# Second layer of a Performer and mixture-of-experts network: a new order of VectorE's instructions within a slot

## The chip, the cores and the metric

The kernel runs on one core of a Trainium2 chip. The metric is the time of one execution on the device, in microseconds; before the change the median of 3 runs is 2103.97 (2103.58 to 2104.86).

## The reference

Two layers, each attention plus a mixture of experts on the same normalised input. The change touches only the second. It works on 8192 tokens of 128 values, in float32:

```python
xn = _layernorm(x, axis=-1)
x = x + _L1_attn_ref(xn, ...) + _L1_ffn_ref(xn, ...)

# attention: random features of queries and keys (16 heads of 8 values, 64 features)
comb = einsum('bhnd,md->bhnm', dn, proj) - norm_sq
comb = comb - jnp.max(comb, axis=-1, keepdims=True)
features = jnp.exp(comb) / math.sqrt(m) + EPS
kv = einsum('bhnm,bhnv->bhmv', k_p, v)
out = einsum('bhnm,bhmv->bhnv', q_p, kv) / (normalizer + EPS)
return out @ proj_w.T + proj_b

# experts: two cycles j, each on the result of the one before
gate = xf @ router_W[j] + router_b[j]
_, ids = jax.lax.top_k(gate + gate_bias[j], 2)            # 2 of 6 experts
weights = softmax(where(sel, gate, -inf))
h = xf @ Wup[e] + bup[e];  h = silu(h @ Wg[e] + bg[e]) * h;  out_e = h @ Wdown[e] + bdown[e]
y = xf + sum_e weights[e] * out_e + two shared experts of the same form
xf = y * rsqrt(mean(y * y) + EPS) * norm_w[j]
```

## The kernel before

The first layer (norm, choice of expert, attention, experts) ends at about 960 us of the span; `second_block` (L1256) does the second. It takes the tokens in groups of 4 tiles of 128. Two groups go side by side, and each passes through two expert cycles; one group in one cycle is a **run**. There are 64 tiles, 16 groups and so 32 runs, in the order group A cycle 1, group B cycle 1, A cycle 2, B cycle 2. `run.cyc` is 0 or 1. Half of a group's attention (2 of its 4 tiles) is done in each of its runs.

A run has 8 steps, `x` = 0 to 7: the two shared experts (`NS` = 2) and the six others. Time is cut into **slots** `k` = 0 to 7, and 8 slots make a **window**. Every engine has its own function `slot(k, prev, run, nxt, far)`, written out by hand, which says in which order that engine works in the slot; semaphores alone tie the engines together. `run` has its expert steps in the window, `prev` is being finished (slots 0 to 4), `nxt` is being prepared. The engines lag each other: TensorE in slot `k` computes the up and gate products of step `k` (L134 to L136) and the down product of step `k - 2` (`down_step`, L2029), VectorE handles step `k - 1` (`behind`). For a step VectorE does:

- the gated product L1659: gate product plus bias, times the up product. Its inputs are one tile in PSUM and one in SBUF.
- silu: L1665 for a shared expert (writes the tile that `down_step` reads), L1669 for another. Both inputs are in SBUF.
- `weigh`, L1674, for the six others: times the routing weight, which SP has spread over the partitions by a DMA (`s_wide_w`, L1580). Three buffers hold these weights, so the last DMAs of a run wait until a `weigh` has freed a buffer; the one for expert 5 waits for the `weigh` that VectorE does in slot 5.

Beside the steps VectorE does, by slot: in 0, 1, 2 and 4 one `feature` each (maximum over the features, L1694, and subtraction, L1696, both from the PSUM tile `s_ps_c` that TensorE's `comb`, L1943, fills in the same slot); in 0 the routing weights (L1651, L1653) and the attention's `normalise` (L1726, L1728, L1730) for `prev`; in 1 `gather` (L1679), which takes the sum of all down products out of PSUM and so frees it for `down_step` of the next run; in 2 and 3, where the next run is a first cycle, `moments` (L1746, L1750) and `norm` (L1755) of its tokens; in 3 `finish` (L1739) and `rms_norm` (L1686); in 5 `values` (L1710) and `lower_rows` (L1704) of the next run; in 6 the mask of the keys' sums (L1717) and `logits` (L1626); in 7 the `router` (L1638 to L1646). Below, a window is **light** where `nxt` is a second cycle and **heavy** where it is a first one and so has `moments` and `norm`.

Three chains run through other engines. ScalarE copies the keys' and queries' upper halves (`s_kq_hi`, L1846), VectorE computes the rest (`s_kq_lo`, L1704); SP writes both to DRAM (L1553, L1556), waits for them and reads them back as `s_rows` in three DMAs (L1562); TensorE's first `comb` of the next window needs all three. POOL adds the variances' epsilon and raises to the power -1/2 (L1443, L1445), then the same for the root mean square (L1528, L1530), which `rms_norm` waits for. POOL also computes the lower half of the turned tokens (`s_x_lo`, L1453) in slot 5. SP's queue is in order: all `s_wide_w` DMAs of a run stand ahead of `s_kq_hi`, `s_kq_lo` and `s_rows` of the next.

An instruction that reads what the one ahead of it on VectorE wrote waits for a semaphore that this one raises; `Chain.link` is an instruction with such a wait for its successor, `Chain.step` one without.

## Time and profile before

| | |
|---|---|
| median of 3 runs | 2103.97 us |
| the profiled execution's own time | 2104.69 us |
| its span, first to last instruction | 2102.4 us |
| VectorE (DVE) busy | 1759.3 us, 84%, 3794 instructions |
| TensorE (PE) busy | 1788.6 us, 85%, 12976 instructions |
| ScalarE (ACT) busy | 1155.3 us, 55% |
| GpSimd (POOL) busy | 572.8 us, 27% |
| granted TensorE clock, mean | 0.963 |

Start and duration in the rows below are in us; a row with x2 merges two instructions in a row, and its duration reaches from the start of the first to the end of the last. In brackets stands the idle time before the instruction and what ended it. The busy time of an engine in a stretch counts overlapping instructions once. DMA instructions on SP's queue (SPq) show the time in which they are issued, not the transfer; "to landing" is from issue to the last byte.

### The profile page before, as it was taken

To read this page: it belongs to the slowest core of one execution; us is meant where nothing else is said; L and a number is where in the kernel's file an instruction comes from. 1 tells how busy PE (TensorE), PEld (TensorE's weight loads), DVE (VectorE), ACT (ScalarE), POOL (GpSimd) and SP (SyncE) were. 2 spreads that over 40 slices of the span, in tenths; PEclk is the share of its full clock that TensorE was granted. 3 is DMA by queue.
4 is the path that set the end of the run, shared out by engine and by line. 5 is a ranking of instruction groups with operands and counts; after the bars stand their busy time and mean duration, and the time that the engine had idled before them with its cause. 6 is when DMAs were issued, how large, how long until landed. Compare 5 with 4: busy or idle time off the path is not lost.

```text
span 2102.4 us, 42854 instructions
## 1 busy us (share of the span) xinstructions
PE 1788.6 (85%) x12976; PEld 1329.1 (63%) x12976; DVE 1759.3 (84%) x3794; ACT 1155.3 (55%) x1854; POOL 572.8 (27%) x803
## 2 busy tenths in 40 slices
PE   7121999999999996893999999999999999899997
PEld 6110565556555564673777777877777777677775
DVE  6565788888888884342999999999999999999997
ACT  3000455555555554340766676766767666767675
POOL 3002244544454444003113031221221211312210
PEclk9985899999999998896999999999999999999999
DMA  6101333333333330562233333333333323333322
GB/s 230 42 0 42 105 108 109 100 101 102 111 103 98 105 108 14 152 175 55 82 93 90 95 95 95 100 92 92 86 102 85 107 80 98 87 96 87 101 83 69
DMA packets 162663, 198.38 MB, mean 94 GB/s; under 512 B 18704, under 2 KB 105712, under 8 KB 162272
## 3 DMA queue, kind: packets, MB, share of 16 engines
q1 hardware_dynamic: 158368, 188.17, 30.8%
q0 software_dynamic: 4160, 8.53, 1.6%
q8 instruction: 71, 1.16, 0.2%
q14 instruction: 64, 0.52, 0.1%
HBM read 125.15 MB, written 54.53 MB: 85 GB/s over the span
## 4 chain that ended last, share of the span: by engine, by line
DVE 21%; PE 18%; issue 7%; ACT 4%; DMA 3%; POOL 1%; SPq 0%; DVEq 0%; POOLq 0%; ACTq 0%
PE s_ps_d L2029 6%; DVE s_gh L1659 5%; DVE s_gh L1669 4%; DVE s_h L1674 3%; PE s_ps_c L1943 2%; DMA s_rows<-kq_dram 2%; DVE s_fmax L1694 2%; PE s_ps_u L134 1%; ACT s_h L1811 1%; DMA kq_dram<-s_kq_hi 1%; PE s_ps_u L136 1%; PE s_ps_u L135 1%; PE s_ps_n L1975 1%; DVE s_h L1665 1%; PE s_ps_c L1934 1%
## 5 line engine op out<-in xcount | busy, mean ns | idle before, releaser
L813 DVE TENSOR_REDUCE a_mx<-a_ps_a 128x2 f32<-128x512 f32 x512 | 328.2, 682 | 74.1 <-PE a_ps_a L975 70.3
L909 ACT ACTIVATE a_ex<-a_ps_s 128x1024 f32<-128x1024 f32 x256 | 262.0, 1024 | 185.3 <-PE a_ps_s L996 182.2
L2029 PEld LDWEIGHTS s_ps_d<-pack,s_h 128*128 128x128 f32 x2048 | 255.5, 191 | 99.3 <-DVE s_h L1674 56.0
L2029 PE MATMUL s_ps_d<-pack,s_h 128*128 128x128 f32 x2048 | 281.4, 280 | 36.3 <-DVE s_h L1674 21.4
L1811 ACT ACTIVATE s_h<-s_ps_u,s_half_ub 128x512 f32<-128x512 f32 x256 | 176.1, 688 | 175.7 <-PE s_ps_u L136 175.1
L1816 ACT ACTIVATE s_th<-s_ps_g,s_half_b 128x512 f32<-128x512 f32 x256 | 175.1, 684 | 69.7 <-PE s_ps_g L136 43.6
L975 PE MATMUL a_ps_a<-a_kz,a_qs 128*128 128x512 f32 x512 | 186.8, 430 | 23.0 <-DMA a_kz<-a_ks 12.6
L996 PE MATMUL a_ps_s<-a_qm,a_kz 128*128 128x256 f32 x1024 | 191.6, 309 | 0.0
L1659 DVE SCALAR_TENSOR_TENSOR s_gh<-s_ps_g,s_gate_b,s_h 128x512 f32<-128x512 f32 x256 | 190.2, 743 | 1.3 <-ACT s_h L1811 1.2
L1011 PE MATMUL a_ps_o<-a_ex,a_vs 128*32 128x256 f32 x2048 | 163.6, 391 | 3.4 <-ACT a_ex L909 1.3
L1694 DVE TENSOR_REDUCE s_fmax<-s_ps_c 128x16 f32<-128x1024 f32 x128 | 155.3, 1213 | 9.4 <-PE s_ps_c L1943 9.4
L1696 DVE TENSOR_TENSOR s_feat<-s_ps_c,s_fmax 128x1024 f32<-128x1024 f32 x128 | 156.7, 1224 | 4.4
L996 PEld LDWEIGHTS a_ps_s<-a_qm,a_kz 128*128 128x128 f32 x1024 | 142.9, 190 | 18.8 <-issue 15.6
L1669 DVE SCALAR_TENSOR_TENSOR s_gh<-s_th,s_gh 128x512 f32<-128x512 f32 x192 | 142.2, 740 | 6.5
L1674 DVE TENSOR_TENSOR s_h<-s_gh,s_wide_w 128x512 f32<-128x512 f32 x192 | 132.8, 692 | 6.5
L1822 ACT ACTIVATE s_feat<-s_feat 128x1024 f32<-128x1024 f32 x128 | 134.4, 1050 | 0.0
L975 PEld LDWEIGHTS a_ps_a<-a_kz,a_qs 128*128 128x128 f32 x512 | 89.6, 192 | 56.3 <-ACT a_full L903 18.9
L134 PE MATMUL s_ps_g<-s_x_hi,s_gate_hi 128*128 128x512 f32 x256 | 122.4, 478 | 3.0 <-DVE s_gh L1659 2.9
L134 PE MATMUL s_ps_u<-s_x_hi,s_up_hi 128*128 128x512 f32 x256 | 123.0, 481 | 0.0
L1943 PE MATMUL s_ps_c<-s_stack_p,s_rows 128*128 128x256 f32 x512 | 94.4, 307 | 21.0 <-DMA s_rows<-kq_dram 13.2
L1518 POOL TENSOR_TENSOR s_res<-x,pack 128x512 f32<-128x512 f32 x16 | 17.6, 1102 | 314.1 <-DVE s_fmax L1694 314.1
L136 PE MATMUL s_ps_u<-s_x_lo,s_up_hi 128*128 128x512 f32 x256 | 101.6, 397 | 0.0
(325 smaller groups left out, 3795.0 us busy)
## 6 DMA issues: line engine op xcount, KB each, us to landing
s_wide_w<-wide_dram SPq DMA_DIRECT2D x192, 256.0 KB, 3.5
s_rows<-kq_dram SPq DMA_DIRECT2D x96, 256.0 KB, 4.1
stack<-a_halves SPq DMA_DIRECT2D x64, 256.0 KB, 2.0
a_kz<-a_ks SPq DMA_DIRECT2D x256, 64.0 KB, 2.1
a_ks<-stack SPq DMA_DIRECT2D x96, 128.0 KB, 2.8
a_qs<-stack SPq DMA_DIRECT2D x96, 128.0 KB, 2.6
kq_dram<-s_kq_hi SPq DMA_DIRECT2D x32, 256.0 KB, 3.7
kq_dram<-s_kq_lo SPq DMA_DIRECT2D x32, 256.0 KB, 3.8
```

Source lines behind the costliest of these rows:

```text
L134: pe.matmul(out, lh, rh, start=start, stop=False)
L813: dve.tensor_reduce(mx[:, r.par, t, 4 * g + 2 * jp:4 * g + 2 * jp + 2], ps_a[place % 2][:, :].rearrange("p (h k) -> p h k", h=2), AX.X, AL ...
L909: act.activation(ex[:, u % 2], ps_s[u % 2][:, :].rearrange("p (j q) -> p j q", j=4), ACT.Exp).then_inc(exped, 1)
L975: pe.matmul(ps[:, :], qs[:, r.par, g, t * P:(t + 1) * P], kz[:, r.par, g, 2 * jp:2 * jp + 2, :], start=True, stop=True).then_inc(rows_made, 1)
L996: last = pe.matmul(ps_s[u % 2][:, j * SEQ:(j + 1) * SEQ], kz[:, b.par, g, j, kt * P:(kt + 1) * P], qm[:, g, :], start=True, stop=True)
L1659: dve.scalar_tensor_tensor(gh[:, x % 2], ps_g[x % 2][:, :], gate_b[:, x:x + 1], h[:, x % 2], ALU.add, ALU.mult).then_inc(gh_ready, 1)
L1669: dve.scalar_tensor_tensor(gh[:, x % 2], th[:, x % 2], 1.0, gh[:, x % 2], ALU.add, ALU.mult).then_inc(full_ready, 1)
L1674: dve.tensor_tensor(h2[:, x % 2], gh[:, x % 2], wide_w[:, e % WIDE, :], ALU.mult).then_inc(h2_ready, 1)
L1694: dve.tensor_reduce(fmax[:, i % 2, :], ps, AX.X, ALU.max).then_inc(f_own, 1)
L1811: act.activation(h[:, x % 2], ps_u[:, :], ACT.Identity, bias=half_ub[:, x:x + 1], scale=0.5).then_inc(h_ready, 1)
L1816: act.activation(th[:, x % 2], ps_g[x % 2][:, :], ACT.Tanh, bias=half_b[:, x:x + 1], scale=0.5).then_inc(th_ready, 1)
L2029: last = pe.matmul(ps_d[:, tiles(t)], h2[:, x % 2, tiles(t)], step(x)[4], start=x == 0 and t == 0, stop=x == STEPS - 1 and t == GROUP - 1, ...
```

## The change

VectorE's instructions of the second layer stay the same in number, kind and operands. Helpers are cut into smaller ones (`router` into `gate_sum`, `compare_lower`, `compare_upper` and `choose`; `routed` into `lead_weight` and `both_weights`; `silu` into `gated`, `silu` and `weigh`; `feature` into `feature_max` and `feature_less`; `values` and `rms_norm` by tile; `normalise` into `denominators`, `inverses` and `normalise`; `moments` into `statistics` and `moments`), and VectorE's `slot` calls them in another order. Where an instruction's predecessor in a chain no longer stands directly ahead of it, the same wait on the same semaphore is written out. The orders of the other engines and of the queues are unchanged.

```diff
-            def router(r):
-
-                own = Chain(dve, route, 9 * r.b)
+            def gate_sum(r):
+
...
+                dve.wait_ge(read[GATE], r.b + 1 + BASE)
+                dve.tensor_tensor(gb[:, :, :], g[:, :, :], wide, ALU.add).then_inc(route, 1)
...
+
+            def compare_lower(r):
+                dve.wait_ge(route, 9 * r.b + 1 + BASE)
+                dve.tensor_tensor(above[:, :, :, 0, :], other, this, ALU.is_ge).then_inc(route, 1)
+
+            def compare_upper(r):
+                dve.wait_ge(route, 9 * r.b + 1 + BASE)
+                dve.tensor_tensor(above[:, :, :, 1, :], other, this, ALU.is_gt).then_inc(route, 1)
+
+            def choose(r):
+
+                own = Chain(dve, route, 9 * r.b + 3)
                 pairs = above[:, :, :, :, :].rearrange("p t e s x -> p t (e s x)")
                 mask = lower_upper[:, :, :, :].rearrange("p e s x -> p (e s x)").unsqueeze(1).broadcast_to([P, GROUP, 2 * E1 * E1])
-                dve.wait_ge(read[GATE], r.b + 1 + BASE)
-                own.link(dve.tensor_tensor(gb[:, :, :], g[:, :, :], wide, ALU.add))
-                own.step(dve.tensor_tensor(above[:, :, :, 0, :], other, this, ALU.is_ge))
-                own.link(dve.tensor_tensor(above[:, :, :, 1, :], other, this, ALU.is_gt))
+                dve.wait_ge(route, 9 * r.b + 3 + BASE)
...
-            def routed(r):
-                own = Chain(dve, route, 9 * r.b + 8)
+            def lead_weight(r):
                 dve.wait_ge(tanh_out, r.b + 1 + BASE)
-                own.link(dve.tensor_tensor(lead[:, :, :], lead[:, :, :], top[:, :].unsqueeze(2).broadcast_to([P, GROUP, E1]), ALU.mult))
+                dve.tensor_tensor(lead[:, :, :], lead[:, :, :], top[:, :].unsqueeze(2).broadcast_to([P, GROUP, E1]),
+                                  ALU.mult).then_inc(route, 1)
+
+            def both_weights(r):
+                dve.wait_ge(route, 9 * r.b + 9 + BASE)
                 dve.wait_ge(made[WT], r.b + BASE)
                 dve.tensor_tensor(w[:, r.side, :, 0:E1], lead[:, :, :], chosen[:, :, :], ALU.add).then_inc(w_ready, 1)
 
-            def silu(r, x):
+            def gated(r, x):
 
                 dve.wait_ge(gate_made, 8 * r.b + x + 1 + BASE)
                 dve.wait_ge(h_ready, 8 * r.b + x + 1 + BASE)
                 dve.scalar_tensor_tensor(gh[:, x % 2], ps_g[x % 2][:, :], gate_b[:, x:x + 1], h[:, x % 2],
                                          ALU.add, ALU.mult).then_inc(gh_ready, 1)
+
+            def silu(r, x):
+
                 dve.wait_ge(gh_ready, 8 * r.b + x + 1 + BASE)
...
+
+            def weigh(r, x):
+
                 e = x - NS
-                dve.scalar_tensor_tensor(gh[:, x % 2], th[:, x % 2], 1.0, gh[:, x % 2],
-                                         ALU.add, ALU.mult).then_inc(full_ready, 1)
                 dve.wait_ge(full_ready, E1 * r.b + e + 1 + BASE)
                 dve.wait_ge(wide_in[e % WIDE], 32 * r.b + 16 + 16 * (e // WIDE) + BASE)
                 dve.wait_ge(down_made, 8 * r.b + x - 1 + BASE)
...
-            def rms_norm(r):
+            def rms_norm(r, which):
 
                 dve.wait_ge(rms_ready, r.b + 1 + BASE)
-                for t in range(GROUP):
+                for t in which:
                     dve.scalar_tensor_tensor(cur[:, r.side, r.cyc + 1, t, :], acc[:, r.side, t, :], rms[:, t:t + 1],
                                              weights("norm_w")[:, r.cyc, :], ALU.mult, ALU.mult).then_inc(cur_ready, 1)
...
-            def feature(r, i):
+            def feature_max(r, i):
 
                 job, _, _ = FEATURES[i]
-                ps = ps_c[:, :].rearrange("p (h m) -> p h m", m=M)
                 dve.wait_ge(c_made, CJ * r.b + job + 1 + BASE)
...
+
+            def feature_less(r, i):
+
                 dve.wait_ge(f_own, 4 * r.b + i + 1 + BASE)
...
@@ -1756,43 +1784,72 @@
                                              rstd[:, t:t + 1].broadcast_to([P, P]), ALU.subtract, ALU.mult).then_inc(xn_ready, 1)
 
             def head(r):
+                statistics(r)
                 moments(r)
                 norm(r)
-                values(r)
+                values(r, 0)
+                values(r, 1)
                 lower_rows(r)
                 logits(r)
-                router(r)
+                gate_sum(r)
+                compare_lower(r)
+                compare_upper(r)
+                choose(r)
 
             def slot(k, prev, run, nxt, far):
-                if k == 7 and nxt:
-                    router(nxt)
-                if k == 0 and run:
-                    routed(run)
                 r, x = behind(k, 1, prev, run)
                 if r:
+                    gated(r, x)
+                if k == 3 and prev:
+                    finish(prev)
+                if k == 5 and nxt:
+                    values(nxt, 0)
+                if k == 7 and nxt:
+                    gate_sum(nxt)
+                if r:
                     silu(r, x)
-                r, x = behind(k, 2, prev, run)
-                if r and x == STEPS - 1:
-                    gather(r)
+                if k == 0 and run:
+                    lead_weight(run)
+                if k == 3 and prev:
+                    rms_norm(prev, (0,))
+                if k == 5 and nxt:
+                    values(nxt, 1)
+                if k == 6:
+                    kv_mask(run)
+                if k == 7 and nxt:
+                    compare_lower(nxt)
+                if r and x >= NS:
+                    weigh(r, x)
+                if k == 0 and run:
+                    both_weights(run)
+                if k == 0 and prev:
+                    denominators(prev)
+                if k == 1 and prev:
+                    gather(prev)
+                if k == 3 and prev:
+                    rms_norm(prev, (1, 2, 3))
+                if k == 5 and nxt:
+                    lower_rows(nxt)
+                if k == 6 and nxt:
+                    logits(nxt)
+                if k == 7 and nxt:
+                    compare_upper(nxt)
+                    choose(nxt)
+                if k == 2 and nxt and nxt.cyc == 0:
+                    statistics(nxt)
+                if k == 3 and nxt and nxt.cyc == 0:
+                    norm(nxt)
+                i = {0: 0, 1: 1, 2: 2, 4: 3}.get(k) if run else None
+                if i is not None:
+                    feature_max(run, i)
+                if k == 0 and prev:
+                    inverses(prev)
+                if k == 2 and nxt and nxt.cyc == 0:
+                    moments(nxt)
+                if i is not None:
+                    feature_less(run, i)
                 if k == 0 and prev:
                     normalise(prev)
-                if k == 3 and prev:
-                    finish(prev)
-                    rms_norm(prev)
-                if nxt and nxt.cyc == 0:
-                    if k == 2:
-                        moments(nxt)
-                    if k == 3:
-                        norm(nxt)
-                if k == 5 and nxt:
-                    values(nxt)
-                    lower_rows(nxt)
-                if k == 6:
-                    kv_mask(run)
-                    if nxt:
-                        logits(nxt)
-                if run and k in (0, 1, 2, 4):
-                    feature(run, {0: 0, 1: 1, 2: 2, 4: 3}[k])
 
             over_runs(dve, head, slot)
 
```

Slot 5 on VectorE, of a light or heavy window: `s_gh` and `s_h` are the expert step, `s_v` is `values`, `s_kq_lo` is `lower_rows`. Before:

```order
L1659 SCALAR_TENSOR_TENSOR s_gh<-s_ps_g,s_gate_b,s_h 128x512
L1669 SCALAR_TENSOR_TENSOR s_gh<-s_th,s_gh 128x512
L1674 TENSOR_TENSOR s_h<-s_gh,s_wide_w 128x512
L1710 TENSOR_TENSOR s_v<-s_ps_m,pack 128x8x2x8 x2
L1704 SCALAR_TENSOR_TENSOR s_kq_lo<-s_ps_c,pack,s_kq_hi 128x256 x2
```

and now:

```order
L1673 SCALAR_TENSOR_TENSOR s_gh<-s_ps_g,s_gate_b,s_h 128x512
L1731 TENSOR_TENSOR s_v<-s_ps_m,pack 128x8x2x8
L1685 SCALAR_TENSOR_TENSOR s_gh<-s_th,s_gh 128x512
L1731 TENSOR_TENSOR s_v<-s_ps_m,pack 128x8x2x8
L1694 TENSOR_TENSOR s_h<-s_gh,s_wide_w 128x512
L1726 SCALAR_TENSOR_TENSOR s_kq_lo<-s_ps_c,pack,s_kq_hi 128x256 x2
```

The first half of `values` stands behind the gated product and ahead of silu, the second half ahead of `weigh`; `lower_rows` stays last.

The end of slot 7 and slot 0: `s_lead` and `s_w` are the routing weights, `s_den`, `s_rec` and `s_at` the attention's normalisation, `s_fmax` and `s_feat` the first feature. Before:

```order
L1659 SCALAR_TENSOR_TENSOR s_gh<-s_ps_g,s_gate_b,s_h 128x512
L1669 SCALAR_TENSOR_TENSOR s_gh<-s_th,s_gh 128x512
L1674 TENSOR_TENSOR s_h<-s_gh,s_wide_w 128x512
L1651 TENSOR_TENSOR s_lead<-s_lead,s_top 128x24
L1653 TENSOR_TENSOR s_w<-s_lead,s_chosen 128x4x6
L1659 SCALAR_TENSOR_TENSOR s_gh<-s_ps_g,s_gate_b,s_h 128x512
L1669 SCALAR_TENSOR_TENSOR s_gh<-s_th,s_gh 128x512
L1674 TENSOR_TENSOR s_h<-s_gh,s_wide_w 128x512
L1726 TENSOR_SCALAR s_den<-s_ps_m 128x16 x2
L1728 RECIPROCAL s_rec<-s_den 128x32
L1730 TENSOR_TENSOR s_at<-s_ps_m,s_rec 128x128 x2
L1694 TENSOR_REDUCE s_fmax<-s_ps_c 128x16
```

and now (slot 0 alone):

```order
L1673 SCALAR_TENSOR_TENSOR s_gh<-s_ps_g,s_gate_b,s_h 128x512
L1685 SCALAR_TENSOR_TENSOR s_gh<-s_th,s_gh 128x512
L1661 TENSOR_TENSOR s_lead<-s_lead,s_top 128x24
L1694 TENSOR_TENSOR s_h<-s_gh,s_wide_w 128x512
L1667 TENSOR_TENSOR s_w<-s_lead,s_chosen 128x4x6
L1747 TENSOR_SCALAR s_den<-s_ps_m 128x16 x2
L1713 TENSOR_REDUCE s_fmax<-s_ps_c 128x16
L1751 RECIPROCAL s_rec<-s_den 128x32
L1718 TENSOR_TENSOR s_feat<-s_ps_c,s_fmax 128x1024
L1756 TENSOR_TENSOR s_at<-s_ps_m,s_rec 128x128 x2
L1673 SCALAR_TENSOR_TENSOR s_gh<-s_ps_g,s_gate_b,s_h 128x512
```

The reciprocal stands between maximum and subtraction, the two products of the normalisation behind the feature; one routing weight is on either side of `weigh`.

Slots 2 and 3 of a heavy window: `s_stats` and `s_mv` are `statistics` and `moments`, `s_res` is `finish`, the first `s_cur` is `rms_norm`, the second `norm`. Before:

```order
L1746 BN_STATS s_stats<-x 128x6 x4
L1750 BN_AGGR s_mv<-s_stats 128x2 x4
L1694 TENSOR_REDUCE s_fmax<-s_ps_c 128x16
L1696 TENSOR_TENSOR s_feat<-s_ps_c,s_fmax 128x1024
L1659 SCALAR_TENSOR_TENSOR s_gh<-s_ps_g,s_gate_b,s_h 128x512
L1669 SCALAR_TENSOR_TENSOR s_gh<-s_th,s_gh 128x512
L1674 TENSOR_TENSOR s_h<-s_gh,s_wide_w 128x512
L1739 TENSOR_TENSOR s_res<-s_ps_n,s_res 128x256
L1686 SCALAR_TENSOR_TENSOR s_cur<-s_acc,s_rms,pack 128x128 x4
L1755 SCALAR_TENSOR_TENSOR s_cur<-x,s_mv,s_rstd 128x128 x4
```

and now:

```order
L1772 BN_STATS s_stats<-x 128x6 x4
L1713 TENSOR_REDUCE s_fmax<-s_ps_c 128x16
L1778 BN_AGGR s_mv<-s_stats 128x2 x4
L1718 TENSOR_TENSOR s_feat<-s_ps_c,s_fmax 128x1024
L1673 SCALAR_TENSOR_TENSOR s_gh<-s_ps_g,s_gate_b,s_h 128x512
L1765 TENSOR_TENSOR s_res<-s_ps_n,s_res 128x256
L1685 SCALAR_TENSOR_TENSOR s_gh<-s_th,s_gh 128x512
L1706 SCALAR_TENSOR_TENSOR s_cur<-s_acc,s_rms,pack 128x128
L1694 TENSOR_TENSOR s_h<-s_gh,s_wide_w 128x512
L1706 SCALAR_TENSOR_TENSOR s_cur<-s_acc,s_rms,pack 128x128 x3
L1783 SCALAR_TENSOR_TENSOR s_cur<-x,s_mv,s_rstd 128x128 x4
```

The variances `s_mv` stand behind the third feature's maximum, `finish` ahead of silu, and the first of four `rms_norm` instructions ahead of `weigh`.

## Rows read from the trace of the kernel before

**Rows 1.** busy times by stretch; columns: PE, PEld, DVE, ACT, POOL, granted clock, DMA, GB/s
```profile
1400.00:1600.00 200.00, 185.73 (x1353) 147.09 (x1356) 192.79 (x371) 135.34 (x240) 42.59 (x47) 1.00 0.33 91
```

**Rows 2.** waits from 1000 to 2080 us: total, times, longest
```profile
DVE s_fmax L1694 <- PE s_ps_c L1943: 2.3, 5, 0.9
...
PE s_ps_d L2029 <- DVE s_h L1674: 20.3, 60, 0.5
PE s_ps_d L2029 <- DVE s_acc L1679: 14.0, 31, 0.5
...
PE s_ps_c L1943 <- DMA s_rows<-kq_dram: 4.5, 7, 1.4
```

**Rows 3.** groups by line, VectorE, 1000 to 2080 us: busy, mean ns, idle before
```profile
L1674 DVE TENSOR_TENSOR s_h<-s_gh,s_wide_w 128x512 f32<-128x512 f32 x188 | 130.1, 692 | 6.4
```

**Rows 4.** VectorE in order of time, slot 5 of a light window: start, duration
```profile
1462.99 0.74 DVE L1659 SCALAR_TENSOR_TENSOR s_gh<-s_ps_g,s_gate_b,s_h 128x512 f32<-128x512 f32 x1
1463.77 0.69 DVE L1669 SCALAR_TENSOR_TENSOR s_gh<-s_th,s_gh 128x512 f32<-128x512 f32 x1
1464.49 0.69 DVE L1674 TENSOR_TENSOR s_h<-s_gh,s_wide_w 128x512 f32<-128x512 f32 x1
1465.10 0.48 DVE L1710 TENSOR_TENSOR s_v<-s_ps_m,pack 128x128 f32<-128x128 f32 x2
1465.69 0.88 DVE L1704 SCALAR_TENSOR_TENSOR s_kq_lo<-s_ps_c,pack,s_kq_hi 128x256 fp32r<-128x256 f32 x2
```

**Rows 5.** the other engines and SP's queue in that slot, and the row loads
```profile
1463.56 0.71 PE L1959 MATMUL s_ps_m<-pack,s_curt 128*128 128x128 f32 x4
...
1465.18 0.84 ACT L1846 ACTIVATE s_kq_hi<-s_ps_c,pack 128x256 fp32r<-128x256 f32 x2 [1.09 <-PE s_ps_c L1934]
...
1465.27 0.32 SPq L1580 DMA_DIRECT2D s_wide_w<-wide_dram  x1
...
1465.68 1.05 PE L2029 MATMUL s_ps_d<-pack,s_h 128*128 128x128 f32 x8
...
1466.19 0.32 SPq L1553 DMA_DIRECT2D kq_dram<-s_kq_hi  x1
...
1469.54 1.27 SPq L1562 DMA_DIRECT2D s_rows<-kq_dram  x3
```

**Rows 6.** DMAs issued 1464.6 to 1467.3: KB, us from issue to landing
```profile
kq_dram<-s_kq_hi SPq DMA_DIRECT2D x1, 256.0 KB, 3.3
```

**Rows 7.** DMAs issued 986 to 988.2, the start of the layer
```profile
kq_dram<-s_kq_hi SPq DMA_DIRECT2D x1, 256.0 KB, 2.1
```

**Rows 8.** slot 0 behind it: TensorE's product, then VectorE
```profile
1475.94 0.72 PE L1943 MATMUL s_ps_c<-s_stack_p,s_rows 128*128 128x256 f32 x4
...
1476.51 0.35 DVE L1728 RECIPROCAL s_rec<-s_den 128x32 f32<-128x32 f32 x1
1476.90 0.49 DVE L1730 TENSOR_TENSOR s_at<-s_ps_m,s_rec 128x128 f32<-128x128 f32 x2
1477.31 1.21 DVE L1694 TENSOR_REDUCE s_fmax<-s_ps_c 128x16 f32<-128x1024 f32 x1
```

**Rows 9.** DMAs issued 1470.3 to 1470.7
```profile
s_rows<-kq_dram SPq DMA_DIRECT2D x2, 256.0 KB, 4.2
```

**Rows 10.** a heavy window, VectorE (slots 2, 3), POOL, VectorE (slot 5)
```profile
1417.47 0.38 DVE L1750 BATCH_NORM_AGGREGATE s_mv<-s_stats 128x2 f32<-128x6 f32 x4
...
1420.91 0.69 DVE L1669 SCALAR_TENSOR_TENSOR s_gh<-s_th,s_gh 128x512 f32<-128x512 f32 x1
...
1422.24 0.41 DVE L1739 TENSOR_TENSOR s_res<-s_ps_n,s_res 128x256 f32<-128x256 f32 x1
...
1419.78 1.01 POOL L1530 TENSOR_TENSOR s_rms<-s_msq,minus_half 128x4 f32<-128x4 f32 x1
...
1429.53 1.27 POOL L1453 TENSOR_TENSOR s_x_lo<-s_curt,s_x_hi 128x512 fp32r<-128x512 f32 x1
...
1429.96 1.39 DVE L1669 SCALAR_TENSOR_TENSOR s_gh<-s_th,s_gh 128x512 f32<-128x512 f32 x1
```

More of the change, by code:

```diff
@@ L1666, in silu @@
                                              ALU.add, ALU.mult).then_inc(h2_ready, 1)
-                    return
+                else:
+                    dve.scalar_tensor_tensor(gh[:, x % 2], th[:, x % 2], 1.0, gh[:, x % 2],
+                                             ALU.add, ALU.mult).then_inc(full_ready, 1)
+            def weigh(r, x):
                 e = x - NS
-                dve.scalar_tensor_tensor(gh[:, x % 2], th[:, x % 2], 1.0, gh[:, x % 2],
-                                         ALU.add, ALU.mult).then_inc(full_ready, 1)
                 dve.wait_ge(full_ready, E1 * r.b + e + 1 + BASE)
```

38 lines of the change are left out of this document (20 added, 18 removed).

## Prediction

> **What bounds the kernel now.** The totals of the whole span mix stages, so I read the busy times by stretch first: in 200 us of the second layer VectorE is busy 192.79 and TensorE 185.73 [rows 1]. Then the waits of those stages: over 1,080 us VectorE waited for TensorE 2.3 us, in five places, while TensorE waited for VectorE's `gather` in each of 31 windows, 14.0 us in all [rows 2]. So VectorE sets the pace of the second layer, and what it saves there is time, until another engine is late. TensorE is only some 4% behind it: the rest turns on that.
>
> What VectorE's small gaps are: L1674 depends on the instruction ahead of it and has 6.4 us of idle time before 188 instructions, 0.034 us each [rows 3]. In the order of time of one slot, L1669 (dependent) starts 0.78 after L1659, which takes 0.74: 0.03 to 0.04 behind its end. L1710 (independent) starts 0.61 after L1674, which takes 0.69: 0.08 **before** its end [rows 4]. A dependent neighbour therefore costs 0.117 us more than an independent one.
>
> The Trainium skill (VectorE: DVE Perf Modes, "The DRAIN you can't avoid") says that the next operation does not start until the pipe is empty and that leaving out semaphores in a chain saves nothing. By that rule the change would save nothing at all; here [rows 4] speak against it, and it is rival 4.
>
> **What the change saves.** No arithmetic is added or removed. I counted the pairs in a window that have something between them now. Slot 0: silu and `weigh`, the two routing weights, denominators and reciprocal, maximum and subtraction, reciprocal and product: 5. Slot 3: 2. Slot 5: 2. Slot 6: 1. Slot 7: 4 (the two sums of the gate, gated and silu, silu and `weigh`, sum and comparison). Together 14; where the next run has its first cycle, slot 2 gives about 3 more. So 14 x 0.117 = 1.6 us in a **light** window (next run's second cycle) and 1.95 in a **heavy** one; over 16 of each 57 us, if nothing else is late. That is the upper bound of the gain (2048). The new waits on semaphores replace links that were there or are long satisfied: nothing. The six dependent steps of `choose` stay as they are.
>
> **What becomes late, part 1: `values` in slot 5.** Its first half moves from behind `weigh` to directly behind the gated product. It needs TensorE's L1959, which ends at 1463.56 + 0.71 = 1464.27 [rows 5]. Before, VectorE came at 1465.10 [rows 4]. Now it comes at 1462.99 + 0.74 - 0.08, less 0.23 from slot 3: 1463.42. It waits 0.9 us, with silu, `weigh` and `lower_rows` queued behind it. Onward: values to 1464.58, silu 1464.50 to 1465.19, second half to 1465.39, `weigh` 1465.31 to 1466.00 (was to 1465.18), `lower_rows` from 1465.92 (was 1465.69). Three things wait for this:
> - TensorE's `down_step` L2029, at 1465.68 before, now at 1466.06: 0.38 later. TensorE runs without a wait from here to slot 0.
> - SP's last `s_wide_w` DMA waits for `weigh`: 1465.27 before, 1466.09 now. On SP's queue the upper rows `kq_hi` come behind it (1466.19, now some 1466.5) [rows 5], then `kq_lo`, then, when `kq_hi` has landed, the three `s_rows` loads.
> - The landing of `kq_hi`: 3.3 us with the wide DMA issued 0.92 us ahead [rows 6], 2.1 us at the start of the layer, where none is ahead [rows 7]. So 1.2 us of it is standing behind the wide DMA. If that one starts 0.82 later, `kq_hi` lands between 0 and 0.82 later; I take 0.8, since a queue that already costs 1.2 is served in order. The rows follow by the same.
>
> **Part 2: slot 0.** VectorE itself would reach the first maximum L1694 (1477.31 before [rows 8]) at 1477.31 + 0.23 - 7 pairs x 0.117 - 0.91 for the reciprocal and the two products that move behind it (from 1476.48 to 1477.39): about 1475.8. TensorE's product L1943 (0.72 long) started at 1475.94 [rows 8]. It had been held up by the `weigh` of slot 7: TensorE waits up to 0.5 for that line, 20.3 us in 60 places [rows 2], and restarts some 0.1 slower, so I take 0.6. That `weigh` now comes 2 us earlier, since `choose` moves behind it. So TensorE can be there at 1475.94 - 0.6 + 0.38 = 1475.7. The last of the three row loads was issued near the end of 1469.54 + 1.27, less its own 0.33, and landed 4.2 later, at 1474.7 [rows 5, 9]; 0.8 later is 1475.5. The maximum starts near 1476.45, 0.85 earlier than before. In other light windows the rows land up to 0.9 later than in this one; over all of them I take a gain of 0.47. In heavy windows TensorE already waits for these rows (4.5 us in 7 of them [rows 2]). In one half of them the maximum comes 0.38 later than before. In the other half the silu of slot 5 had lost 0.69 to a POOL instruction that ended at 1430.80 (L1669 1.39 us instead of 0.69, beside L1453 [rows 10]); the wait for values now takes its place, `weigh` hardly moves, and the maximum comes 0.20 earlier.
>
> **Part 3: the attention normalisation moves behind the first feature.** Reciprocal between maximum and subtraction: from 0.034 to 0.35 - 0.17, +0.15. Two products (0.49 together [rows 8]) before the next slot: +0.40. So whoever waits for what follows the first maximum waits 0.56 longer: `gather`, and behind it TensorE.
>
> **Part 4: light windows from `gather` to `lower_rows`.** TensorE waits for `gather` in every window [rows 2] and then, with ScalarE's `up` and `q_turned` between, has no slack up to `kq_hi`, for which `lower_rows` waits already (its first start, 1465.69, follows the first half of L1846, begun at 1465.18 [rows 4, 5]). The pairs of slots 3 and 5 save nothing there. Light window: +0.56 + 0.04 (`weigh` of slot 3 is later behind `finish` and one norm) - 0.47 = **+0.13 us**.
>
> **Part 5: heavy windows, slot 2.** The four variances L1750 move behind the maximum; they ended at 1417.85, now 0.91 later. POOL's chain from there to the end of L1530 took 1420.79 - 1417.85 = 2.94, so rms is ready at 1421.70. VectorE's silu was at 1420.91; slot 2 saves 0.32 of that, and `finish` (0.41, less 0.08 and 0.117) now stands ahead of it: 1420.80 to 1421.49. The first `rms_norm`, moved ahead of `weigh`, could start at 1421.41 [rows 10]: with the signal 0.35 is lost. Of the 0.58 saved in slots 2 and 3, 0.23 is left. Heavy window: +0.56 - 0.23 + 0.09 (mean of +0.38 and -0.20) = **+0.42 us**.
>
> Sum: 16 x 0.13 + 16 x 0.42 = 8.8 us. The profiled execution took 2104.69 (span 2102.4), the median is 0.7 lower: 2112.8. I say **2112 us**, slower by 0.4%. A measurement of this kernel can tell about 0.2% (4.2 us) from no change.
>
> **Rivals.**
> 1. *The wide DMA does not push `kq_hi`* (shift 0 to 0.4 instead of 0.8). For it: the loads land within 3.3 to 6 us by what else is in flight, not by one neighbour. Then the first maximum comes 0.7 to 0.8 earlier in light windows and is no later in heavy ones: in all between 0.2 us lost and 0.5 us won for every four windows, 2105 to 2100. Decides: the landing of `kq_hi` against its issue.
> 2. *VectorE keeps what it saves* because TensorE runs further ahead than I think and V is ready earlier. For it: the totals [rows 1, 2], in which nobody but VectorE is at the limit. Against: the end of L1959 is tied to TensorE's own queue. It decides whether L1959 ends before VectorE's new arrival in slot 5, 0.9 us earlier than in the trace: then `weigh` and the DMAs behind it stay in time too, and only the moved normalisation (0.56) and the rows remain. Half of the 57 us kept gives 2076, a third 2085.
> 3. *POOL's rms power collides with silu in slot 3.* Now L1530 runs 1420.69 to 1421.70 and silu (both inputs in SBUF) wants 1420.80; L1453 held such a silu for 0.69 [rows 10]. If so 0.42 more in each heavy window: 2119. No row shows a POOL instruction on 4 elements holding anything, so its price is between 0 and that. The Trainium skill (SBUF — State Buffer, "SBUF: two separate sides") calls the shared ports a lock held for the whole instruction, which would be this case.
> 4. *The change does not do what it says*: an independent neighbour costs as much as a dependent one, the new order only brings the waits. The light windows then lose about 0.5 each, the heavy ones the same: 2120. The gaps of 0.08 [rows 4] speak against it.
>
> **How the numbers follow.** Forecast 0.47, rival 1 0.17, rival 2 0.23, rival 3 0.10, rival 4 0.03. Slower by over 0.2%: 0.47 less 0.04 for its own lower edge, plus 0.10, 0.03 and 0.02 of rival 1 = 0.58. Within 0.2%: that 0.04 and 0.13 of rival 1 = 0.17. Faster: rival 2 and 0.02 of rival 1 = 0.25. The likeliest case's own range is 2106 to 2117 (the shift of `kq_hi` between 0.4 and 0.8, the rms wait between 0 and 0.5). The range of 8 in 10 is 2084 to 2122: it takes in rivals 1, 3 and 4 and the weaker half of rival 2.
>
> **What would show it.** In slot 5 VectorE idles about 0.9 us ahead of the first values, released by TensorE's product of V, 14 us over the light windows. VectorE idles before the first maximum in nearly every window, released by TensorE, and TensorE's product before it waits for the rows' DMA in far more windows than 7 [rows 2]. The `kq_hi` load takes about 3.7 us or more from issue to landing. Before the first `rms_norm` VectorE waits some 0.3 us for POOL in half the windows. Busy gaps: the dependent instructions that have a neighbour between them start 0.08 before its end. Wrong if VectorE's waits for TensorE stay under 10 us in all (then rival 2), or if the windows keep VectorE's full load and no gap shrinks (rival 4).

## The result and the profile after

| | before | changed |
|---|---|---|
| median | 2103.58 us | 2099.86 us |
| lowest and highest of 13 runs | 2101.06 to 2105.71 | 2094.97 to 2102.58 |
| profiled execution, its span | 2104.69, 2102.4 us | 2097.46, 2095.2 us |

The ratio is 0.9982, 95% interval 0.9974 to 0.9991: 3.7 us less. That is just under the 0.2% that the prediction took as the least difference that counts, but the interval lies below 1. The forecast was 2112, 8.8 us more in the terms of its sum; the span got 7.2 us shorter. The sum missed by 16.0 us between the two profiled executions and by 12.1 between forecast and median: the profiled execution of before lies 1.1 over its median, that of the change 2.4 under its own, so 3.5 of the 7.2 are scatter that the ratio does not show. The steps below are weighed in the traces.

Busy times by stretch, changed kernel, 200 us of the second layer (the row of [rows 1]):

```profile
1400.00:1600.00 200.00, 185.96 (x1373) 148.25 (x1366) 185.54 (x373) 137.41 (x243) 42.06 (x46) 1.00 0.32 90
```

TensorE is busy as before, VectorE 7 us less than in [rows 1]: the engine that set the pace now has idle time of its own. The waits from 1000 to 2080 us (total, times, longest) say where:

```profile
DVE s_fmax L1713 <- PE s_ps_c L2000: 21.5, 31, 1.7
DVE s_v L1731 <- PE s_ps_m L2016: 21.0, 31, 0.8
DVE s_den L1747 <- PE s_ps_m L2054: 7.8, 23, 0.3
DVE s_cur L1706 <- POOL s_rms L1530: 3.8, 14, 0.3
```

TensorE's waits in the same stretch:

```profile
PE s_ps_d L2086 <- DVE s_h L1694: 25.5, 63, 1.0
PE s_ps_n L2059 <- DVE s_at L1756: 23.5, 31, 0.8
PE s_ps_c L2000 <- DMA s_rows<-kq_dram: 9.3, 16, 1.2
```

Before, VectorE waited for the product ahead of the first maximum in 5 windows, now in all 31; the wait for values (L1731) is new in all 31; TensorE's 14.0 us for `gather` are gone and 23.5 us for `s_at` are there. Slot 5 of a light window, VectorE in order of time (to hold against [rows 4]):

```profile
1459.12 0.74 DVE L1673 SCALAR_TENSOR_TENSOR s_gh<-s_ps_g,s_gate_b,s_h 128x512 f32<-128x512 f32 x1
1460.66 0.29 DVE L1731 TENSOR_TENSOR s_v<-s_ps_m,pack 128x128 f32<-128x128 f32 x1 [0.80 <-PE s_ps_m L2016]
1460.87 0.68 DVE L1685 SCALAR_TENSOR_TENSOR s_gh<-s_th,s_gh 128x512 f32<-128x512 f32 x1
1461.47 0.28 DVE L1731 TENSOR_TENSOR s_v<-s_ps_m,pack 128x128 f32<-128x128 f32 x1
1461.67 0.68 DVE L1694 TENSOR_TENSOR s_h<-s_gh,s_wide_w 128x512 f32<-128x512 f32 x1
```

The wait for values is there as forecast (0.80 against 0.9), and the neighbours that depend on nothing now start 0.08 before the end of the one ahead (1460.66 + 0.29 = 1460.95, start 1460.87). SP's queue there (to hold against [rows 5]):

```profile
1462.44 0.32 SPq L1580 DMA_DIRECT2D s_wide_w<-wide_dram  x1
1462.95 0.32 SPq L1553 DMA_DIRECT2D kq_dram<-s_kq_hi  x1
1463.38 0.37 SPq L1556 DMA_DIRECT2D kq_dram<-s_kq_lo  x1
1466.89 1.27 SPq L1562 DMA_DIRECT2D s_rows<-kq_dram  x3
```

`kq_hi` lands 3.9 us after its issue here, against 3.3 in [rows 6].

**Where the 16 us are.** I compared the traces window by window, from the start of the fourth maximum (slot 4 of a run) to the first maximum of the next run. A heavy window is one of two kinds: H1, in which GpSimd issues four `s_yr` loads (L1467; they fetch single rows of the first layer's result by index) in slots 5 and 6, and H2, without them. The rest are light (where such loads fall in one, they are issued earlier and have landed before the rows start). Each number is a mean over 7 windows (light: 15), worked out from starts in the traces and from the last landing of the row loads:

```
us after the fourth maximum's start     rows issued  rows landed  product ends  first maximum
light   before                             9.18        14.57        16.07          16.71
        changed                           10.07        15.42        16.31          16.35
H1      before                             9.90        16.11        17.04          17.41
        changed                           10.62        15.99        16.83          16.87
H2      before                            10.61        16.23        17.13          17.41
        changed                           10.44        15.86        16.71          16.74
```

In light windows the rows come 0.85 later, as forecast (0.8). In H1 they are issued 0.72 later and, in these two traces, land **no later**. In H2 they are issued a little earlier, since silu no longer meets GpSimd's L1453. The first maximum comes 0.54 (H1) and 0.67 (H2) earlier, where the forecast had it 0.38 later and 0.20 earlier. From `gather` to `gather` a light window got 0.08 us shorter (forecast: 0.13 longer) and a heavy one 0.39 shorter (forecast: 0.42 longer): 16 x 0.08 + 16 x 0.39 = 7.5 us, near the span's 7.2. The light windows are right to some 0.2 us each; the heavy ones hold 13 of the 16.

One H1 window of the kernel before, the one of the seven in which the rows took longest, in order of time, GpSimd, SP's queue and VectorE:

```profile
1811.55 1.24 POOL L1467 DMA_INDIRECT s_yr<-slots_out,s_place  x1 [0.16 <-issue]
1813.09 0.95 POOL L1467 DMA_INDIRECT s_yr<-slots_out,s_place  x1 [0.30 <-issue]
...
1813.72 1.28 SPq L1562 DMA_DIRECT2D s_rows<-kq_dram  x3
...
1821.58 1.23 DVE L1694 TENSOR_REDUCE s_fmax<-s_ps_c 128x16 f32<-128x1024 f32 x1 [0.21 <-PE s_ps_c L1943]
```

The issues of DMAs between 1814.5 and 1815.2, the last two of the three row loads, us from issue to landing (median):

```profile
s_rows<-kq_dram SPq DMA_DIRECT2D x2, 256.0 KB, 5.5
```

The same window of the changed kernel, and its last two row loads (1809.6 to 1810.2):

```profile
1805.41 1.24 POOL L1467 DMA_INDIRECT s_yr<-slots_out,s_place  x1 [0.16 <-issue]
1806.95 0.94 POOL L1467 DMA_INDIRECT s_yr<-slots_out,s_place  x1 [0.30 <-issue]
...
1808.27 2.13 SPq L1562 DMA_DIRECT2D s_rows<-kq_dram  x3
...
1814.71 1.23 DVE L1713 TENSOR_REDUCE s_fmax<-s_ps_c 128x16 f32<-128x1024 f32 x1 [1.24 <-PE s_ps_c L2000]
```

```profile
s_rows<-kq_dram SPq DMA_DIRECT2D x2, 256.0 KB, 4.0
```

Before, the last `s_yr` load was issued 0.63 us ahead of the first row load, now 1.32 ahead: the rows lie less beside it. Here the last two took 1.5 us less; from the first issue to the last landing it is 0.84 less as a mean of the seven windows (5.37 instead of 6.21), for an issue 0.72 later.

Seven windows of one trace are a thin base, since they scatter (landing at 15.24 to 16.86 before). Six traces issue the rows of H1 at 9.6 to 9.9 (before, experiments 1, 3, 7, 10 and 11), in the terms of the table: they land at 15.3 to 16.1, 15.64 as a mean, and the kernel before is the latest of the six. The four that issue them at 10.6 (changed, experiments 2, 4 and 5) land them at 16.0 to 16.1, 16.02 as a mean. So of 0.9 us in the issue some 0.4 come through to the landing, neither all nor nothing.

### The profile page after: what moved, and what is told of

Its sections match the earlier page's. It is cut to its first block, busy times and chain, and to the rows that moved or that the text cites. A ratio compares the mean times of both kernels' runs of the same rounds, so it can differ in the third digit from the quotient of the medians.

```text
span 2095.2 us, 42854 instructions
## 1 busy us (share of the span) xinstructions
PE 1785.4 (85%) x12976; PEld 1326.6 (63%) x12976; DVE 1720.4 (82%) x3794; ACT 1161.1 (55%) x1854; POOL 569.9 (27%) x803
## 4 chain that ended last, share of the span: by engine, by line
PE 22%; DVE 14%; issue 7%; DMA 7%; POOL 2%; SPq 1%; ACT 0%; DVEq 0%; POOLq 0%; ACTq 0%
PE s_ps_d L2086 6%; DMA s_rows<-kq_dram 4%; DMA kq_dram<-s_kq_hi 3%; DVE s_fmax L1713 3%; DVE s_gh L1673 2%; DVE s_h L1694 2%; PE s_ps_c L2000 2%; DVE s_gh L1685 2%; PE s_ps_n L2032 1%; PE s_ps_u L134 1%; PE s_ps_u L136 1%; PE s_ps_g L134 1%; PE s_ps_u L135 1%; PE s_ps_m L2016 1%; PE s_ps_g L136 1%
## 5 line engine op out<-in xcount | busy, mean ns | idle before, releaser
L909 ACT ACTIVATE a_ex<-a_ps_s 128x1024 f32<-128x1024 f32 x256 | 262.0, 1024 | 185.7 <-PE a_ps_s L996 182.7
L1673 DVE SCALAR_TENSOR_TENSOR s_gh<-s_ps_g,s_gate_b,s_h 128x512 f32<-128x512 f32 x256 | 190.1, 743 | 0.9 <-ACT s_h L1868 0.8
L1685 DVE SCALAR_TENSOR_TENSOR s_gh<-s_th,s_gh 128x512 f32<-128x512 f32 x192 | 136.0, 708 | 3.4
L134 PE MATMUL s_ps_u<-s_x_hi,s_up_hi 128*128 128x512 f32 x256 | 123.2, 481 | 0.0
L134 PE MATMUL s_ps_g<-s_x_hi,s_gate_hi 128*128 128x512 f32 x256 | 119.4, 466 | 0.0
L136 PE MATMUL s_ps_g<-s_x_lo,s_gate_hi 128*128 128x512 f32 x256 | 101.8, 398 | 0.0
```

The lines of the kernel that those rows point to most:

```text
L134: pe.matmul(out, lh, rh, start=start, stop=False)
L909: act.activation(ex[:, u % 2], ps_s[u % 2][:, :].rearrange("p (j q) -> p j q", j=4), ACT.Exp).then_inc(exped, 1)
L1673: dve.scalar_tensor_tensor(gh[:, x % 2], ps_g[x % 2][:, :], gate_b[:, x:x + 1], h[:, x % 2], ALU.add, ALU.mult).then_inc(gh_ready, 1)
L1685: dve.scalar_tensor_tensor(gh[:, x % 2], th[:, x % 2], 1.0, gh[:, x % 2], ALU.add, ALU.mult).then_inc(full_ready, 1)
```

## Experiments

All times stand beside runs of the kernel before on the same chip: 2100.92 us for the first four, 2100.51 for the second four, 2101.40 for the last three. By its ratio the changed kernel stands 3.7 us under.

**1. Values put back behind weigh** (on the changed kernel).

```diff
-                if k == 5 and nxt:
-                    values(nxt, 0)
...
-                if k == 5 and nxt:
-                    values(nxt, 1)
...
                 if k == 5 and nxt:
+                    values(nxt, 0)
+                    values(nxt, 1)
                     lower_rows(nxt)
```

> The changed kernel with both halves of values behind weigh again; all else as changed. Theory A (the wide DMA, and with it kq_hi and the rows, are pushed by the values wait; in light windows that is what bounds the first maximum): the rows land 0.6 to 1.0 us earlier against the fourth maximum in light windows and the first maximum comes about 0.5 earlier there; in heavy windows the rows hardly move, because there another transfer delays them. 16 x 0.5 = 8 us less than the changed kernel: about 2092. Theory B (the gain of the change is VectorE's shorter gaps, the place of values costs nothing): two broken pairs a window are given up, 32 x 2 x 0.117 = 7 us: about 2107.

2082.36 us, ratio 0.9910 (0.9895 to 0.9924): 18.6 under before, so 15 under the changed kernel, where theory A said 8. The side is clear, B falls. In the traces the rows are issued 1.02 earlier in light windows and land 0.92 earlier (14.50), and the product ends 0.63 earlier (15.68), because TensorE's `down_step` no longer waits for the delayed `weigh` either (in experiment 8, where `weigh` stays late and the rows land as early, the product ends at 16.19); the first maximum is 0.63, 0.38 (H1) and 0.14 (H2) earlier: 16 x 0.63 + 8 x 0.52 = 14.2 us. In H1 the rows are issued 0.95 earlier and land 0.39 earlier, so there is a push in H1 too, but a smaller one.

**2. The normalisation put back ahead of the first maximum** (on the changed kernel).

```diff
+                if k == 0 and prev:
+                    inverses(prev)
+                    normalise(prev)
                 if i is not None:
                     feature_max(run, i)
-                if k == 0 and prev:
-                    inverses(prev)
...
-                if k == 0 and prev:
-                    normalise(prev)
```

> The changed kernel with reciprocal and the two products of the normalisation ahead of the first maximum again. Theory A: VectorE idles 21.5 us ahead of the first maximum in 31 windows, 0.69 each; the 0.82 of reciprocal and products fit nearly whole into that, the maximum comes 0.13 later, and what follows it 0.48 earlier: 31 x 0.35 = 11 us less, about 2089. Theory B (TensorE, not VectorE, sets the stretch from the first maximum to gather): the move saves nothing there and the maximum is 0.13 later: 2100 to 2104.

2090.63, ratio 0.9952 (0.9939 to 0.9965): 10.3 under before, 6.6 under the changed kernel. A has the side, but 6.6 instead of 11: the maximum came 0.49 later in light windows (a mean; 0.30 to 0.62), not 0.13, and the way from there to `gather` 0.48 shorter, so that the gain is in H1 and H2 alone.

**3. Both put back.** The two diffs together.

> The changed kernel with both undone: values behind weigh, normalisation ahead of the first maximum. Theory A: VectorE reaches the first maximum earlier by the wait for values that is gone, and the product is there earlier in light windows: 0.48 saved in each of 31 windows and about 0.4 more in the light ones: 21 us less, about 2079. Theory B (VectorE's own load is the bound by then): the 0.82 are all on the path, and it is no faster than with the normalisation alone put back.

2078.42, ratio 0.9890 (0.9875 to 0.9904): 22.5 under before. Theory A. VectorE is busy 193.20 of 200 us again and TensorE 189.16:

```profile
1400.00:1600.00 200.00, 189.16 (x1410) 153.34 (x1411) 193.20 (x383) 139.19 (x246) 40.54 (x45) 1.00 0.33 95
```

**4. The variances put back ahead of the third maximum** (on the changed kernel).

```diff
                     statistics(nxt)
+                    moments(nxt)
...
-                if k == 2 and nxt and nxt.cyc == 0:
-                    moments(nxt)
```

> The changed kernel with the four variances directly behind the statistics, ahead of the third maximum, as before. Theory A (rms is late because of them): the wait of VectorE for rms, 3.8 us in 14 places, is gone and nothing else changes but the pairs: 4 us less, about 2096. Theory B: the third maximum comes 0.57 later, TensorE behind it too, and the heavy windows lose what slot 2 saved, 0.3 x 16 = 5 us: about 2105.

2098.68, ratio 0.9989 (0.9980 to 0.9997): not to be told from the changed kernel (0.9974 to 0.9991). In the trace the wait for rms is gone, the third maximum comes 0.52 later and the fourth at the same time as with the change: what the two theories name cancels.

**5. The values move alone** (on the order of before).

```diff
                 if r:
                     gated(r, x)
+                if k == 5 and nxt:
+                    values(nxt, 0)
                 if r:
                     silu(r, x)
+                if k == 5 and nxt:
+                    values(nxt, 1)
                 if r and x >= NS:
                     weigh(r, x)
...
-                    values(nxt, 0)
-                    values(nxt, 1)
                     lower_rows(nxt)
```

> The kernel before with one move alone: the first half of values between gated product and silu, the second between silu and weigh. Theory A: the wait for TensorE's product of V holds silu and weigh, the wide DMA, kq_hi and the rows by 0.7 to 1.0 us in light windows; VectorE came to the first maximum 0.65 after the product there, so 0.3 to 0.4 of it shows: 16 x 0.35, and nothing or a gain in the heavy windows where silu escapes POOL: 5 us more, about 2107. Theory B (in heavy windows too the rows follow their issue): 16 x 0.35 + 8 x 0.7 = 11 us more, about 2113.

2105.09, ratio 1.0019 (1.0010 to 1.0028): 4.6 over before, theory A's 5. (Its profiled execution lies 1.9 under its median and that of before 1.1 over its own; the 31 windows of the traces alone differ by 0.9, which with these 3.0 makes 3.9.) VectorE's wait, from 1000 to 2080 us:

```profile
DVE s_v L1731 <- PE s_ps_m L2006: 17.7, 31, 0.6
```

This shows the step that missed with one move alone. In H1 the rows are issued 0.73 later (10.63) and land 0.14 **earlier** (15.97), and the first maximum is where it was (17.42 against 17.41). In light windows they are issued and land 0.57 and 0.59 later, and the maximum comes 0.23 later.

**6. All `s_yr` loads in slot 5** (on the kernel before; GpSimd alone is changed).

```diff
-                        fetch(far, (0, 1))
-                    if k == 6:
-                        fetch(far, (2, 3))
+                        fetch(far, (0, 1, 2, 3))
```

> The kernel before with GpSimd issuing the last two of its four s_yr loads in slot 5 with the first two, instead of in slot 6; VectorE's order as before. Theory A (in every fourth window these loads share the DMA engines with the rows and hold them): the rows there need 5.4 us from the first issue to the last landing instead of 6.2, like in the other windows. In time little, since VectorE was 0.4 behind the product there: 0 to 3 us less, 2098 to 2101. Theory B (the rows are late for another reason, such as the store of the output): the 6.2 stay.

2111.24, ratio 1.0048 (1.0035 to 1.0061): 10.7 over before, which neither theory had. But the question has its answer: in H1 the rows took 5.42 us from the first issue to the last landing instead of 6.21 (in seven windows 5.1 to 5.9, before 5.6 to 7.0), and landed at 15.00 instead of 16.11 (0.32 of that is their own earlier issue, 9.58 instead of 9.90). Issued no later than before but without the last two loads beside them, they take what the changed kernel's take. The time went elsewhere: L1453, which stands behind the loads on GpSimd, now met VectorE in slot 6. GpSimd's and VectorE's rows:

```profile
1400.93 1.28 POOL L1453 TENSOR_TENSOR s_x_lo<-s_curt,s_x_hi 128x512 fp32r<-128x512 f32 x1
```

```profile
1400.33 0.17 DVE L1624 TENSOR_TENSOR s_g<-s_ps_m,pack 128x24 f32<-128x24 f32 x1
1400.54 1.72 DVE L1636 TENSOR_TENSOR s_gb<-s_g,pack 128x24 f32<-128x24 f32 x1
1402.30 0.31 DVE L1637 TENSOR_TENSOR s_above<-s_gb 128x144 f32<-128x144 f32 x1
```

A sum of 24 elements took 1.72 us instead of some 0.18 and ended 0.05 behind L1453 (1402.21), although its row starts 0.39 ahead of L1453's; so it is in all seven such windows. TensorE's waits for `s_gh` ahead of L134 grew from 2.9 to 9.2 us with it.

**7. The routing of slot 7 as a block behind weigh** (on the order of before).

```diff
-                if k == 7 and nxt:
-                    gate_sum(nxt)
-                    compare_lower(nxt)
-                    compare_upper(nxt)
-                    choose(nxt)
...
                 if r and x >= NS:
                     weigh(r, x)
+                if k == 7 and nxt:
+                    gate_sum(nxt)
+                    compare_lower(nxt)
+                    compare_upper(nxt)
+                    choose(nxt)
```

> The kernel before with one move alone: the routing (sum, two comparisons, choice) of slot 7 as a block behind weigh instead of ahead of the gated product; no pair gets a neighbour in between. Theory P (the change gains by shorter gaps): no difference, 2101. Theory O (what it gains is that weigh of slot 7 no longer stands behind the routing, so TensorE waits less): TensorE's wait for weigh shrinks, the first product of the features starts up to 0.6 earlier, but VectorE with the same load does not follow: its own load bounds the windows, so at most 5 us less, 2096. A loss is possible if the second half of the routing comes late for the weights: 2105.

2107.74, ratio 1.0036 (1.0023 to 1.0049): 7.2 over before. The product ends 0.59 earlier in light windows (15.48), which is theory O and the prediction's 0.6, but VectorE does not follow. Its routing weight, first thing in slot 0, now waits for ScalarE's answer to the choice (VectorE's waits, 1000 to 2040 us):

```profile
DVE s_lead L1661 <- ACT s_top L1906: 8.4, 31, 0.3
```

The wait takes 8.4 us in all. One dependent pair is broken here after all, the two sums of the gate, which the expectation overlooked: 31 x 0.117 = 3.6 us to the good. That leaves 4.8, which is what the windows of the two traces differ by; the medians say 7.2. The change has gated product and silu between the choice and that weight, and there the wait is not in the list.

**8. The last wide load behind `kq_hi`** (on the changed kernel, SP's queue alone; `wide` is the body of the loop below, its wait for `weigh` included).

```diff
                 sp.dma_start(kq_dram[0], kq_hi[:, :, :].rearrange("p a n -> p (a n)").bitcast(F32)).then_inc(hi_out, 16)
+                if run:
+                    wide(run, E1 - 1)
...
-                for e in range(E1):
+                for e in range(E1 - 1):
```

> The changed kernel with SP's queue altered in one place: the last s_wide_w load of a run is issued behind kq_hi instead of ahead of it (and of the store of the output). Theory A (kq_hi stands behind the wide load): kq_hi lands 2.1 to 2.8 us after its issue instead of 3.4 to 4.1, the rows come about 1 us earlier in all windows, the first maximum with them as far as TensorE allows, 0.5 to 0.6 in light windows, 0.3 in heavy ones: about 13 us less than the changed kernel, 2085, near the version with values put back. Theory B (kq_hi shares the engines with whatever is in flight and gains nothing): 2097, as the changed kernel, or slower if the wide load comes late for weigh in slot 0.

2085.30, ratio 0.9929 (0.9916 to 0.9942): 15.2 under before, 11.5 under the changed kernel; theory A said 13. Median from issue to landing, 1000 to 2040 us, changed kernel and this one:

```profile
kq_dram<-s_kq_hi SPq DMA_DIRECT2D x30, 256.0 KB, 3.9
```

```profile
kq_dram<-s_kq_hi SPq DMA_DIRECT2D x31, 256.0 KB, 2.1
```

So 1.8 of the 3.9 us were spent behind the wide load. The rows come 0.92 earlier in light windows, 1.46 in H2 and 0.20 in H1. The third load now waits for the landing of `kq_lo`, which stands behind the wide load instead, in every window, and longest in H1 (issued at 11.45, against 10.87 in light windows and 10.69 in H2). TensorE, not the rows, then ends the wait in light windows: the maximum comes only 0.11 earlier there, 0.80 in H2.

**9. Both back and the wide load behind `kq_hi`.** The diffs of 3 and 8.

> Values and normalisation put back, and the last s_wide_w load issued behind kq_hi. With values and normalisation back VectorE reaches the first maximum 0.6 after the product in light windows, so earlier rows give nothing there; in heavy windows the product still waits for the rows. Theory A: 0.1 to 0.2 in the windows where s_yr is in flight, 0.5 in the other heavy ones, 8 x 0.65 = 5 us less than the version with both back: about 2073. Theory B (VectorE's own load is 0.1 behind there too): 2078, no difference.

2077.02, ratio 0.9886 (0.9871 to 0.9901). The first maximum is 0.47 (H1) and 0.17 (H2) earlier than in experiment 3, 5 us by that count; the medians show 1 to 2, within the two intervals. Which is the faster of the two stays open; both beat both kernels.

**10. The routing alone** (slots 7 and 0 as in the change, all else in the order of before).

```diff
-                if k == 7 and nxt:
-                    gate_sum(nxt)
-                    compare_lower(nxt)
-                    compare_upper(nxt)
-                    choose(nxt)
-                if k == 0 and run:
-                    lead_weight(run)
-                    both_weights(run)
...
                     gated(r, x)
+                if k == 7 and nxt:
+                    gate_sum(nxt)
                 if r:
                     silu(r, x)
+                if k == 0 and run:
+                    lead_weight(run)
+                if k == 7 and nxt:
+                    compare_lower(nxt)
                 if r and x >= NS:
                     weigh(r, x)
+                if k == 0 and run:
+                    both_weights(run)
+                if k == 7 and nxt:
+                    compare_upper(nxt)
+                    choose(nxt)
```

> The kernel before with the routing of slots 7 and 0 alone in its new places (sum, one comparison and both weights between the dependent steps, the rest behind weigh). As a block behind weigh it cost 7 us. Theory P (shorter gaps are the gain): some 6 pairs of a window are here, 31 x 6 x 0.117 = 22 us, nearly all that the version with both back gains: about 2080. Theory Q (the gain lies in slots 2, 3 and 6): at most 5 us less, 2096 or more.

2084.21, ratio 0.9918 (0.9905 to 0.9932): 17.2 under before. Theory P has the side, with 17 of its 22 us. Against experiment 7, with the same routing behind `weigh` as one block, five pairs more are broken and the wait of 8.4 us is gone: 31 x 5 x 0.117 + 8.4 = 26.5 us expected, 24.4 measured.

**11. Both back, and the routing back too.** The diff of experiment 10 the other way, on experiment 3.

> The version with both back, and the routing of slots 7 and 0 as a block ahead of the gated product again: what is left of the change is slots 2, 3 and 6 and the pairs of slot 0 without the weights. Theory P: TensorE has no slack from gather to kq_hi, so slot 3 saves nothing in light windows; slot 2 gives 0.3 to 0.5 in the 16 heavy ones: 5 to 8 us less than before, 2093 to 2096. Theory Q: nearly the whole gain stays, about 2080.

2093.95, ratio 0.9964 (0.9951 to 0.9978): 7.5 under before, theory P's 5 to 8. With experiment 10 that makes 24.7; both at once gave 22.5.

## Why the prediction missed

The chance of a gain was put at 0.25 and the forecast was a loss. Step by step:

- **The gap of a dependent neighbour.** 0.117 us, as read from [rows 3, 4]; experiment 10 against 7 gives 24.4 us where the count, with the wait, gives 26.5; without any gain from gaps it would be the 8.4 us of the wait alone. Rival 4 falls. The Trainium skill (VectorE: DVE Perf Modes, "The DRAIN you can't avoid") says that the next operation does not start until the pipe is empty, and adds that one that is not held starts earlier. The prediction took the first half alone as the rule; the traces agree with the second, by 0.08 us.
- **Part 1, values.** The wait (21.0 us in 31 places), the later `weigh`, the later wide load and the rows 0.85 later came as said, in light windows. Experiments 1, 5 and 8 each show one link. The move costs 15 us in the changed kernel and 5 on the order of before; the prediction gave it no price of its own.
- **Part 2, light windows.** First maximum from `gather`: 0.56 earlier, forecast 0.47 less 0.04. The 0.6 by which TensorE restarts earlier is 0.59 in experiment 7.
- **Part 2, heavy windows: the step that failed.** "In heavy windows TensorE already waits for these rows (4.5 us in 7 of them [rows 2]). In one half of them the maximum comes 0.38 later than before." The push of 0.8 was carried over from light windows. In H1 it reached the issue of the rows (0.72 later, 0.73 in experiment 5) and not their landing (0.12 and 0.14 earlier, against 0.8 later), because the `s_yr` loads had held the rows before: with the last two of these loads issued earlier, in experiment 6, the rows took 5.42 instead of 6.21. Over all traces some 0.4 of the push comes through, as said above. The miss at the landing, 0.92, is the whole miss at H1's first maximum (0.38 later forecast, 0.54 earlier measured). In H2 the maximum came 0.67 earlier, not 0.20: the product ended 0.42 earlier, where the prediction had "`weigh` hardly moves", and VectorE had been 0.28 behind it and now is 0.04. Size of this step: forecast +0.09 as a mean, measured -0.61, 16 x 0.70 = 11.2 of the 16 us, two thirds of them in H1.
- **Part 3, the normalisation.** +0.48 from first maximum to `gather`, forecast 0.56. That is 1.3 us over 16 windows of either kind, 2.6 in all.
- **Part 4.** TensorE has no slack from `gather` to `kq_hi`: the fourth maximum comes 0.20 earlier in light windows and TensorE's product of V ends 0.22 later after it, net nothing, as said.
- **Part 5, slots 2 and 3.** rms wait 0.27 (forecast 0.35), and from `gather` to the fourth maximum 0.26 saved (forecast 0.23).

Rival 1 (the wide load does not push `kq_hi`) falls by experiment 8. The measured 2099.86 lies next to its 2105 to 2100 and inside the range of 2084 to 2122, but by another path than any that the prediction took: that agreement is luck. Rival 2 named the right side and the wrong place: `values` did come late in every window, and VectorE kept some 4 to 7 of the 57 us because the rows came no later in the heavy ones. Rival 3 falls by the trace of the changed kernel, GpSimd and VectorE in slot 3 of a heavy window:

```profile
1417.31 1.01 POOL L1530 TENSOR_TENSOR s_rms<-s_msq,minus_half 128x4 f32<-128x4 f32 x1
```

```profile
1417.40 0.68 DVE L1685 SCALAR_TENSOR_TENSOR s_gh<-s_th,s_gh 128x512 f32<-128x512 f32 x1
1418.35 0.35 DVE L1706 SCALAR_TENSOR_TENSOR s_cur<-s_acc,s_rms,pack 128x128 f32<-128x128 f32 x1 [0.27 <-POOL s_rms L1530]
```

The silu runs its usual 0.68 beside L1530, in all 14 such windows. By the lock that the Trainium skill describes (SBUF — State Buffer, "SBUF: two separate sides") it would have been held. With L1453 on 512 columns the traces agree that VectorE is held (1.39 us in [rows 10], 1.72 for 24 elements in experiment 6), with L1530 on 4 columns they do not.

What stays open: why the rows beside `s_yr` take longer (5.7 to 6.3 us instead of 5.4), whether by bytes or by descriptors; no run here tells these apart. Nor is it shown why the landing in H2 came 0.37 earlier at an issue only 0.17 earlier.

## What to carry to other kernels

Small independent instructions between dependent ones are worth their 0.1 us each only where the one moved up is ready: move those whose inputs are long there (the routing gave 17 us by itself), and leave where it was what waits for another engine (moving values cost 15 in this order and 5 alone) or what others wait for (moving the normalisation cost 4 to 7). Before a delay is carried from one window to another, ask per window who comes last and what else is in flight there: a transfer that shares its time with another one need not land as much later as it is issued. The wait list says who comes last in its counts: VectorE waited for the product in 5 of 31 windows, so in the other 26 it came last itself.

## What the runs showed of the hardware

- Two independent neighbours on VectorE overlap by 0.08 us, dependent ones stand 0.03 to 0.04 apart, for instructions of 24 to 1024 columns nearly alike. The pair that stands out is the variances behind their statistics (L1746, L1750), 0.145 apart in the kernel before.
- The GpSimd instruction L1453, on 512 columns of SBUF, held VectorE ones with all operands in SBUF, a small one too: 24 columns took 1.72 us. VectorE's L1673, with one operand in PSUM, kept its 0.74 beside it, and the 1.01 us of L1530 on 4 columns held nothing.
- A DMA issued behind another on the same queue paid 1.8 us for it (3.9 against 2.1 us for 256 KB, experiment 8).
- Row loads issued 0.9 us later, beside GpSimd's loads by index, landed 0.4 us later as a mean over ten traces.
